# Five sum buffers in place of four for the experts' outputs, four neighbouring rows per partition, and a final sum in halves

## What was changed

Expert e now adds to table e % 5 instead of table e % 4 (its place in the chunk). `clashes` works out which earlier tiles hold another expert of the same table; tile t of a chunk then waits for tiles up to t of the chunk before, no longer for tile t + 1. Token t * 128 + p of a batch has row 4p + t of the tables, so that one partition reads four neighbouring rows (4 KB) in one piece; x is handed over and out is handed back in that arrangement. Five tables are filled with zeros, read back and added. The first batch of `second` loads its five tables into five places at once; `combine` adds in halves of 512 columns and ACT issues the stores, a half each. In `experts` the loads of rows 1 to 4 go ahead of the weights, and ACT does one small Silu at the start.

```diff
-ACCS = 4
+ACCS = 5
@@ experts
+        def clashes(n, t):
+            mine = {(n * EC + m) % ACCS: n * EC + m for m in (t, t + 1)}
+            waits = {}
+            for k in range(ROW_TILES * n + t - 1, max(-1, ROW_TILES * (n - 3)), -1):
+                n_, t_ = divmod(k, ROW_TILES)
+                for e in (n_ * EC + t_, n_ * EC + t_ + 1):
+                    if mine.get(e % ACCS, e) != e:
+                        waits[t_] = max(waits.get(t_, 0), n_ + 1)
+            return waits
...
             rows(0)
+            rows(1)
             weights(1)
-            rows(1)
             for n in range(2, NCH):
+                if n < XRING:
+                    rows(n)
                 weights(n)
-                rows(n)
+                if n >= XRING:
+                    rows(n)
...
+            act.activation(gate[0][:, 0, 0:1], G["ident"][0:INTER, 0:1], ACT.Silu)
             split_rows(0)
...
-                dve.tensor_tensor(to_row[x][:, :], xs[x][:, :, D + E].bitcast(I32), G["offset"][:, :], ALU.add).then_inc(picked, 1)
+                dve.tensor_tensor(to_row[x][:, :], xs[x][:, :, D + E].bitcast(I32), G["offset"][:, n % ACCS, :], ALU.add).then_inc(picked, 1)
...
-                    if n:
-                        for before in range(max(0, t - 1), min(ROW_TILES, t + 2)):
-                            pool.wait_ge(summed[before], 16 * n)
+                    for before, count in sorted(clashes(n, t).items()):
+                        pool.wait_ge(summed[before], 16 * count)
@@ combine
         def _(sp):
-            for g in range(NG):
+            for g in range(B):
                 if g >= YR:
-                    sp.wait_ge(added, ACCS * (g - YR + 1))
+                    sp.wait_ge(added, adds(g - YR, ACCS - 1, 1))
                 for m in range(ACCS):
-                    sp.dma_start(y[g % YR][m][:, :].rearrange("p (t d) -> p t d", d=D),
-                                 rows_of(d["sums"][moe][m][0:T], g)).then_inc(loaded[g][m], 16)
-            for g in range(NG):
-                sp.wait_ge(added, (g + 1) * ACCS)
-                sp.dma_start(rows_of(out, g),
-                             G["x"][:, g * TPB * D:(g + 1) * TPB * D].rearrange("p (t d) -> p t d", d=D)).then_inc(stored, 16)
-            sp.wait_ge(stored, 16 * NG)
+                    src = d["sums"][moe][m][g * S:(g + 1) * S].rearrange("(p t) i -> p (t i)", p=P)
+                    sp.dma_start(y[g % YR][m][:, :], src).then_inc(loaded[g][m], 16)
+
+        @block.scalar
+        def _(act):
+            for g in range(B):
+                for half in range(2):
+                    act.wait_ge(added, adds(g, ACCS - 1, half))
+                    act.dma_start(out[g][:, half * HALF:(half + 1) * HALF], part(G["x"], g, half)).then_inc(stored, 16)
+            act.wait_ge(stored, 16 * 2 * B)
...
                 for m in range(ACCS):
                     dve.wait_ge(loaded[g][m], 16)
-                    if m:
-                        dve.wait_ge(added, g * ACCS + m)
-                    dve.tensor_tensor(xg, xg, y[g % YR][m][:, :], ALU.add).then_inc(added, 1)
+                    for half in range(2):
+                        if m:
+                            dve.wait_ge(added, adds(g, m - 1, half))
+                        to = part(G["x"], g, half)
+                        dve.tensor_tensor(to, to, part(y[g % YR][m], 0, half), ALU.add).then_inc(added, 1)
@@ first, x loads
-                sp.dma_start(tiles_x(b), x_rows[:, b * TPB:(b + 1) * TPB]).then_inc(loaded_x[b], 16)
+                sp.dma_start(tiles_x(b), d["x"][b]).then_inc(loaded_x[b], 16)
@@ second
-            load_sums(0, 0)
-            load_sums(0, 1)
-            load_weights(0)
-            load_sums(0, 2)
-            load_sums(0, 3)
+            for m in range(ACCS):
+                sp.dma_start(first_sums[m], sums_of(0, m)).then_inc(first_in[m], 16)
+                if m == 2:
+                    load_weights(0)
...
+                    if n == prep_at(b) + 2:
+                        load_sums(b, 4)
...
-                    if b and a in (0, 3):
-                        for m in ((0, 1) if a == 0 else (2, 3)):
+                    if b and a in (0, 2, 4):
+                        for m in {0: (0, 1), 2: (2, 3), 4: (4,)}[a]:
                             add_sums(b, m)
```

More of the change, by code:

```diff
@@ L343, in s @@
         return sem(f"{tag}_{name}")
-    NG = NT // TPB
-    YR = 3
-    loaded = [[s(f"sums_in{g}_{m}") for m in range(ACCS)] for g in range(NG)]
+    YR, HALF = 3, TPB * D // 2
+    loaded = [[s(f"sums_in{g}_{m}") for m in range(ACCS)] for g in range(B)]
     added, stored = s("added"), s("stored")
@@ L350, in combine, with part, adds @@
         y = [[sb(f"y{g}_{m}", [P, TPB * D], F32, c) for m in range(ACCS)] for g in range(YR)]
-        def rows_of(flat, g):
-            return flat.rearrange("(t p) d -> p t d", p=P)[:, g * TPB:(g + 1) * TPB]
+        def part(tile, g, half):
+            at = g * TPB * D + half * HALF
+            return tile[:, at:at + HALF]
+        def adds(g, m, half):
+            return 2 * (g * ACCS + m) + half + 1
         @block.sync
         def _(sp):
-            for g in range(NG):
+            for g in range(B):
@@ L368, in _ @@
         @block.vector
         def _(dve):
-            for g in range(NG):
-                xg = G["x"][:, g * TPB * D:(g + 1) * TPB * D]
+            for g in range(B):
                 for m in range(ACCS):
                     dve.wait_ge(loaded[g][m], 16)
-                    if m:
-                        dve.wait_ge(added, g * ACCS + m)
-                    dve.tensor_tensor(xg, xg, y[g % YR][m][:, :], ALU.add).then_inc(added, 1)
+                    for half in range(2):
[3 more added lines that the diff above has]
+                        dve.tensor_tensor(to, to, part(y[g % YR][m], 0, half), ALU.add).then_inc(added, 1)
@@ L676, in _ @@
             kvb = d["kvb"].rearrange("(h r) l -> r h l", r=NOPE + DV)
-            x_rows = d["x"].rearrange("(t p) i -> p t i", p=P)
             def load_x(b):
-                sp.dma_start(tiles_x(b), x_rows[:, b * TPB:(b + 1) * TPB]).then_inc(loaded_x[b], 16)
+                sp.dma_start(tiles_x(b), d["x"][b]).then_inc(loaded_x[b], 16)
             load_x(0)
@@ L1332, in _ @@
                 dve.memset(G["owner"][at_:at_ + size, t, m:m + 1], 1.0)
-                dve.memset(G["offset"][at_:at_ + size, t:t + 1], m * SUM_ROWS)
+                for v_ in range(ACCS):
+                    dve.memset(G["offset"][at_:at_ + size, v_, t:t + 1], (v_ * EC + m) % ACCS * SUM_ROWS)
             dve.wait_ge(loaded["gate"], 32)
@@ L1413, in number @@
             def number(b):
-                pool.iota(rows[b % 2][:, :, D + E:D + E + 1].bitcast(I32), pattern=[[P, TPB], [0, 1]],
-                          base=b * S, channel_multiplier=1).then_inc(ids_ready, 1)
+                pool.iota(rows[b % 2][:, :, D + E:D + E + 1].bitcast(I32), pattern=[[1, TPB], [0, 1]],
+                          base=b * S, channel_multiplier=TPB).then_inc(ids_ready, 1)
             def low(job):
@@ L1595, in second @@
     sums_in, added = [s(f"sums_in{i}") for i in range(2)], s("sums_added")
+    first_in = [s(f"first_sums_in{m}") for m in range(ACCS)]
     raw_in, w_hi, w_lo = [s(f"raw_in{i}") for i in range(RAWS)], s("w_hi"), s("w_lo")
@@ L1654, in normed, with flat_sums @@
             return sums[0][:, :, :] if kind == PREP else rows[b % 2][:, :, 0:D]
+        def flat_sums(i):
+            return sums[i][:, :, :].rearrange("p t i -> p (t i)")
+        first_sums = [flat_sums(0), flat_sums(1), p[0][:, 0:TPB * D], p[1][:, 0:TPB * D], p_hl[0][:, :].bitcast(F32)[:, 0:TPB * D]]
         def split_part(n, i, part):
@@ L1671, in _, with sums_of @@
         def _(sp):
+            def sums_of(b, m):
+                return d["sums"][MOE][m][b * S:(b + 1) * S].rearrange("(p t) i -> p (t i)", p=P)
             def load_sums(b, m):
@@ L1675, in load_sums @@
                     sp.wait_ge(added, b * ACCS + m - 1)
-                elif b:
+                else:
                     sp.wait_ge(h_lo, job_no[PREP, b - 1] + 1)
-                src = d["sums"][MOE][m][b * S:(b + 1) * S].rearrange("(t p) i -> p t i", p=P)
-                sp.dma_start(sums[m % 2][:, :, :], src).then_inc(sums_in[m % 2], 16)
+                sp.dma_start(flat_sums(m % 2), sums_of(b, m)).then_inc(sums_in[m % 2], 16)
             def load_weights(h):
@@ L2007, in add_sums @@
             def add_sums(b, m):
-                dve.wait_ge(sums_in[m % 2], 16 * (2 * b + m // 2 + 1))
+                if b == 0:
+                    dve.wait_ge(first_in[m], 16)
+                    src = first_sums[m]
+                else:
+                    per = (ACCS + 1 - m % 2) // 2
+                    dve.wait_ge(sums_in[m % 2], 16 * (per * (b - 1) + m // 2 + 1))
+                    src = flat_sums(m % 2)
                 if m:
                     dve.wait_ge(added, b * ACCS + m)
-                flat = sums[m % 2][:, :, :].rearrange("p t i -> p (t i)")
```

(10 more changed lines are left out.)

## The computation

```python
x = x + 0.5 * ffn(layernorm(x));  x = x + attn0(layernorm(x));  x = x + 0.5 * ffn(layernorm(x))
x = x + 0.5 * moe(layernorm(x))
x = x + attn1(x)
x = x + 0.5 * moe(layernorm(x))

def moe(x):        # T = 2048 tokens, 48 experts of 96 slots, 8 choices of each token
    ...            # xb[e, c]: the token in slot c of expert e
    g, u = split(einsum("ech,eoh->eco", xb, gate_up_proj))
    out = einsum("eci,ehi->ech", silu(g) * u, down_proj)
    y = out[flat_e, minimum(pos_c, CAP - 1)]
    return zeros_like(x).at[tok].add(y * w[:, None])
```

## Baseline

| | before |
|---|---|
| time, median of 3 (lowest to highest) | 1493.68 us (1493.18 to 1495.37) |
| the profiled execution, and its span | 1493.78 us, 1492.1 us |
| busy share of the span: PE, DVE, ACT, POOL | 76%, 74%, 46%, 43% |
| mean granted TensorE clock | 0.899 |
| 36 scatters of experts m0, first and last start | 564.1 and 661.7 us |
| 36 scatters of experts m1, first and last start | 1356.4 and 1452.6 us |
| scatter, issue to landing: min, median, max | 3.7, 5.0, 8.0 us |
| 1380 to 1420 us: PE, DVE, ACT, POOL busy | 27.25, 23.36, 20.00, 23.54 of 40 us |
| the same stretch: DMA share, GB/s | 0.83, 222 |
| 1420 to 1460 us: DMA share, GB/s | 0.49, 63 |
| 1460 to 1492 us (combine): DVE busy, DMA share, GB/s | 19.60 of 32 us, 1.01, 328 |

### Profiler output for the unedited kernel

The page is one execution under the profiler, slowest core; times in us unless marked ns, Lnnn a source line. Parts: engine busy times, 40 slices in busy tenths (PEclk is TensorE's granted clock), DMA queues, the critical chain, the costliest instruction groups (busy, mean ns, idle before and its releaser), DMA issues. The chain is left out here.

```text
span 1492.1 us, 28355 instructions
## 1 busy us (share of the span) xinstructions
PE 1134.1 (76%) x10300; PEld 775.5 (52%) x10300; DVE 1099.5 (74%) x2592; ACT 684.8 (46%) x1729; POOL 642.6 (43%) x875
## 2 busy tenths in 40 slices
PE   3897978888776436633998998999999999827640
PEld 2554545555444235521565665666666666626530
DVE  6597989998887447614898776877887777648625
ACT  1554454555443136513665554454545455327520
POOL 2254455556877206650333223335654532204560
PEclk8999999999998658866999999999999999958875
DMA  8199856766786158844686399667655444428858
GB/s 247 36 198 168 163 128 149 149 118 124 150 173 131 27 156 219 209 48 127 136 155 134 72 169 184 155 144 172 156 129 99 85 104 74 73 76 251 226 75 284
DMA packets 444079, 211.66 MB, mean 142 GB/s; under 512 B 351429, under 2 KB 435955, under 8 KB 443936
## 3 DMA queue, kind: packets, MB, share of 16 engines
q1 hardware_dynamic: 427280, 188.48, 57.1%
q0 software_dynamic: 14592, 20.81, 7.4%
q10 hardware_dynamic: 2064, 0.52, 0.2%
HBM read 74.04 MB, written 54.33 MB: 86 GB/s over the span
## 5 line engine op out<-in xcount | busy, mean ns | idle before, releaser
L951 ACT ACTIVATE p<-s_ps,nmax 128x512 f32<-128x512 f32 (+3 forms) x256 | 131.8, 526 | 169.8 <-DVE nmax L1108 167.0
L1887 ACT ACTIVATE p_<-s_ps_,nmax_ 128x512 f32<-128x512 f32 (+3 forms) x256 | 131.7, 526 | 117.7 <-DVE nmax_ L1972 116.2
L1433 POOL TENSOR_SCALAR p_hl<-p,rinv 128x512 f16<-128x512 f32 (+3 forms) x256 | 173.3, 677 | 22.1
L2169 POOL TENSOR_SCALAR p_hl_<-p_,rinv_ 128x512 f16<-128x512 f32 (+3 forms) x256 | 161.0, 629 | 22.1
L1122 DVE SCALAR_TENSOR_TENSOR p_hl<-p,rinv_s,p_hl 128x512 f16<-128x512 f32 (+3 forms) x256 | 148.0, 627 | 16.7 <-POOL p_hl L1433 16.7
L2167 POOL TENSOR_SCALAR rinv_s_<-rinv_ 128x4 f32<-128x4 f32 x64 | 14.7, 229 | 332.1 <-DVE rinv_ L1977 294.1
L847 PE MATMUL s_ps<-kT,qT 128*128 128x512 f16 (+3 forms) x768 | 137.0, 307 | 19.1 <-ACT p L951 17.5
L1986 DVE SCALAR_TENSOR_TENSOR p_hl_<-p_,rinv_s_,p_hl_ 128x512 f16<-128x512 f32 (+3 forms) x256 | 139.2, 564 | 7.6 <-POOL p_hl_ L2169 7.6
L1755 PE MATMUL s_ps_<-kTh,qT_ 128*128 128x512 f16 (+3 forms) x768 | 130.2, 301 | 7.1 <-DVE kTh L1966 7.1
L1769 PE MATMUL o_ps_<-pT,v 128*128 128x512 f16 (+3 forms) x768 | 116.3, 302 | 16.8 <-issue 11.5
L1108 DVE TENSOR_REDUCE nmax<-s_ps 128x1 f32<-128x512 f32 (+3 forms) x256 | 107.1, 475 | 6.7 <-PE s_ps L847 6.1
(11 more groups left out here) (290 smaller groups left out, 2524.9 us busy)
## 6 DMA issues: line engine op xcount, KB each, us to landing
sums<-blank_sums SPq DMA_DIRECT2D x32, 512.0 KB, 3.6
gu<-gup SPq DMA_DIRECT2D x16, 768.0 KB, 5.5
rows<-blank_rows SPq DMA_DIRECT2D x8, 1386.0 KB, 9.8
sums_sb<-sums SPq DMA_DIRECT2D x16, 512.0 KB, 5.8
y<-sums SPq DMA_DIRECT2D x16, 512.0 KB, 8.7
dn<-down SPq DMA_DIRECT2D x16, 384.0 KB, 6.7
gu_<-gup SPq DMA_DIRECT2D x8, 768.0 KB, 5.8
xs<-rows SPq DMA_DIRECT2D x12, 462.0 KB, 3.6
```

Of the source, the lines that this page charges most:

```text
L951: act.activation(p_tile(n, i), s_ps[:, Q_AT[i]:Q_AT[i] + (i + 1) * P], ACT.Exp, bias=nmax[par][:, i:i + 1], accum_out=total[par][:, i:i + ...
L1433: pool.tensor_scalar(split_part(n, i, 0), p_tile(n, i), rinv[par][:, i:i + 1], P_SCALE, ALU.mult, ALU.mult).then_inc(hi_pool, 1)
L1887: act.activation(p[par][:, Q_AT[i]:Q_AT[i] + cols], s_ps[:, Q_AT[i]:Q_AT[i] + cols], ACT.Exp, bias=nmax[par][:, i:i + 1], accum_out=total[ ...
L2169: pool.tensor_scalar(split_part(n, i, 0), p[par][:, Q_AT[i]:Q_AT[i] + (i + 1) * P], rinv[par][:, i:i + 1], P_SCALE, ALU.mult, ALU.mult).th ...
```

## Expected

The prediction took a ring of waits between scatter landings, row loads and TensorE, not an engine, to set the pace in experts; -22 (waits) -4 (small gains) +6 (fifth table, net) = -20 us, giving 1474 us, between 1462 and 1487.

## On the chip

Run time went down by 0.7%.

The changed kernel takes 1485.17 us (median of 13 runs, 1479.87 to 1491.41) against 1495.12 us (13 runs, 1488.52 to 1499.34) for the kernel before: ratio 0.993, 95% interval 0.9913 to 0.9947. It is 10 us faster, half of the forecast 20 us; the median lies at the upper end of the forecast range of 1462 to 1487 us. The profiled execution took 1488.62 us, 3.4 us above its median, so its lead of 5.2 us in the span (1492.1 to 1486.9 us) is smaller than the timed lead.

A forecast was written before the change was run, and what follows sets the result against it.

The forecast's parts named there:

- the relaxed waits between the scatters: Experts stages: with five tables each scatter waits for the one three places back, not two; 11 us gained per stage.
- the 7 us: Gains beside table and waits: 2 earlier rows and Silu, 2 first batch's loads, 3 halves and shorter last store.
- earlier rows and the Silu: Experts stages: row loads sent earlier and the Silu done ahead of time give perhaps 2 us in all.
- loading the first batch's tables at once: Start of the second attention: five table loads issued at once gain 2 us.
- halves and the shorter last store: Combine: halves that hide the 0.28 us gap, and a shorter last store, return about 3 us.
- the 0.28 us before each final addition: Combine: additions come every 1.51 us; this was taken as a gap that halves would hide.
- The price of the fifth table: Combine: 20 additions for 16, 6 us more; second attention: three more additions and ten more zero fills, 3 us.
- the 20 us that a stage could gain at most: Experts stage: one scatter slot of 1.85 us saved in each of 11 turns; half, 11 us, counted per stage.
- The rival: Experts: DMA engines are the real limit, scatters gain nothing, extra table costs 6 and 3 us: about 1499 us; no chance given.

## Afterwards

### Why the prediction was right in its direction and off by half

- The main cause of the measured 10 us is the relaxed waits between the scatters, as forecast. A kernel with five tables that kept the old waits took 1506.04 us, the changed one 1485.17 us: 20.9 us, where I had put 22 us (11 for each experts stage). Between the same two kernels the rows of 36 scatters shrank from 97.95 and 99.55 us to 90.34 and 91.62 us, 15.5 us in all. Two more kernels with the new waits and the same ring of rows took 86.3 to 91.6 us for such a row, three more with the old waits 95.6 to 98.1 us. At the end of a stage, where TensorE has next to nothing left to do, GpSimd of the kernel before stood idle for 1.2 us ahead of each of the last two chunks:

```profile
1448.88 1.55 POOL L331 DMA_INDIRECT sums<-ys_,to_row_  x1 [1.19 <-DMA sums<-ys_,to_row_]
1450.73 1.55 POOL L331 DMA_INDIRECT sums<-ys_,to_row_  x1 [0.30 <-issue]
1452.58 1.55 POOL L331 DMA_INDIRECT sums<-ys_,to_row_  x1 [0.31 <-issue]
```

  With the new waits the scatters follow one another every 1.85 us there:

```profile
1437.86 1.55 POOL L345 DMA_INDIRECT sums<-ys_,to_row_  x1 [0.30 <-DMA sums<-ys_,to_row_]
1439.72 1.55 POOL L345 DMA_INDIRECT sums<-ys_,to_row_  x1 [0.30 <-DMA sums<-ys_,to_row_]
1441.57 1.55 POOL L345 DMA_INDIRECT sums<-ys_,to_row_  x1 [0.30 <-issue]
1443.42 1.55 POOL L345 DMA_INDIRECT sums<-ys_,to_row_  x1 [0.30 <-DMA sums<-ys_,to_row_]
```

- The step that failed most is the 7 us that I credited to everything beside the fifth table and its waits: 2 for earlier rows and the Silu, 2 for loading the first batch's tables at once, 3 for halves and the shorter last store. With four tables and all of this, the layout included, the kernel takes 1493.38 us, only 1.6 us below the 1495.01 of before. Inside that the layout alone brings 6.2 us (1488.80 us), and the other small parts together cost 4.6 us (1493.38 - 1488.80).

- The layout was not in my sum at all. I had read the 0.28 us before each final addition as a gap that halves would hide, and it was a wait for data: with 4 KB pieces it went for whole additions too (fifteen in 19.27 us), and combine took 28.16 in place of 32.26 us. There was nothing left for halves to hide.

- Halves and stores by ACT, which I had at a gain of 3 us, made combine longer: with four tables 29.82 us, against 28.16 us for whole additions with stores by SyncE. The tail after the last addition shrank, from 3.95 to 2.51 us, but the additions took 23.67 in place of 20.68 us. Stores issued while loads are still under way hold up the loads: with the stores of the changed kernel moved behind the loads the additions took 26.39 us in place of 29.96 and combine 34.35 in place of 36.20. The Trainium skill, "DMA: Bandwidth & Descriptors", section "Queues, rings and completion order", says that SyncE and ACT each own a queue row on the same 16 engines and that an engine takes turns between rows packet by packet. The trace agrees in so far as the additions begin to wait for loads, eight times for 0.15 to 0.83 us, once the stores run; the turns themselves can't be seen in it.

- Earlier rows, which I had as a gain, lengthen the start of an experts stage. From the first row load to the first scatter the five kernels with the new order of loads took on average 24.9 and 24.7 us in the two stages, the three with the old order 23.9 and 23.0. The Silu was not tried alone.

- Loading the first batch's tables at once brought 1.2 of its 2 us, by single traces. From the last scatter of the first experts stage to the first reciprocal of the second attention the kernel before took 43.78 us, the layout alone 42.77, the layout with the loads at once and four tables 41.53, the changed kernel 42.61: 1.2 us for the loads, on top of 1.0 us for the layout, and the fifth table takes most of it back.

- The price of the fifth table was mis-sized. I counted 6 us for four more additions in combine and 3 us for three more in the second attention with ten more fills, 9 in all. Kernels with the same waits and five or four tables differ by 12.7 us (1506.04 and 1493.38 us), uncertain by some 3 us. Combine was nearly right: 36.59 against 29.82 us, 6.8 us. The second attention was not: it grew by 4.2 to 7.5 us. Of these 3.8 us are the three additions alone, each of which lengthened its turn of the loop by its full 1.26 us; the rest changes from trace to trace, and whether the ten fills, the extra loads or chance moved it was not tried.

- Added up by timed kernels: layout -6.2, the other small parts +4.6, the fifth table +12.7, the relaxed waits -20.9, together -9.8 us. Forecast for the same parts: -7 for the first two, +9 for the table, -22 for the waits, together -20. So 5.4 of the missing 10 us lie in the small parts, 3.7 in the table, 1.1 in the waits. Each part was timed on top of the ones named before it; what it is worth in another order was not tried.

- I had expected the new waits to bring half of the 20 us that a stage could gain at most, since the DMA engines and TensorE would take over. The size was right, the limits are other than I said. With seven places for row tiles TensorE's 20 us of waits for rows went, and the time fell by 2.5 us only, because ACT then waited 23.4 us for a place in the ring of results, set free by the same landings. In that kernel the DMA share was 0.97 in the first half of the stage and 0.67 in the second, where GpSimd was busy 36 of 47 us. So the chain of scatters and landings bounds the second half; that the DMA engines bound the first is read from their share and was not tried.

- The rival, that scatters gain nothing since landings stretch under denser traffic, is refuted: with the new waits undone the kernel took 1506.04 us, so they gained 20.9 us, and the median landing stayed at 5.0 us before and after. 1506.04 us is also where the changed kernel would have stood had they gained nothing. I gave 1499 for it: the table costs more than I counted, and the small parts bring less.

### What to carry to other kernels

An extra buffer that relaxes a wait is worth only what is left after it has been filled and read back: here 13 us of additions and loads bought 21 us of waits, and in a loop whose VectorE has no slack each addition cost its full length. Split a change of many small parts by timed kernels before crediting the parts: the layout alone was a clear gain, and the other small parts, timed together, lost most of it. Read a constant gap before a row of like instructions as a wait for what the profile names, here the loads, until an experiment shows otherwise. Before a stretch of one trace is set against that of another, look at how far it moves between kernels that don't differ in it: here by up to 4 us.

### What the runs showed of the hardware

- Loading 512 KB from DRAM to 128 partitions in 1 KB pieces was markedly slower than in 4 KB pieces. SyncE took a median of 1.41 us to issue a load of 1 KB pieces and 0.44 us for one of 4 KB; the whole of combine, its stores included, moved 325 GB/s at a DMA share of 1.00 with the first and 372 GB/s at 0.95 with the second. The Trainium skill, "DMA: Bandwidth & Descriptors", gives in its opening table 512 B as the least transfer for line rate; here 1 KB did not reach the rate of 4 KB, and the measurement decides.
- The issue and landing times of the scatters moved with the traffic: 1.55 us each at the end of a stage, up to 2.7 us (3.5 us before) in its second chunk, and landings from 3.6 to 8.8 us with a median of 5.0 us.
- Executions of the changed kernel spread over 11.5 us (1479.87 to 1491.41) at a granted clock between 0.896 and 0.906, while seven places for row tiles gave six executions within 1.6 us (1481.88 to 1483.52). Why that kernel is so steady was not tried.
